# The second bias of a graph layer: from an addition on VectorE to a copy into PSUM on ScalarE

### What is the reference?

```python
h = x + segment_sum(x[src], dst, num_segments=50000)   # x: 50000 x 512, fp32; 25000 edges
h = relu(h @ W1 + b1)                                  # 512 x 512
h = relu(h @ W2 + b2)                                  # 512 x 512
y = x + h
out = (y - mean(y)) / sqrt(var(y) + 1e-5)              # over the 512 columns of each row
```

### What does the change do?

ScalarE copies `b2_all` (the second bias, the same in each partition) into the PSUM bank of the second product (`seed`), and TensorE's products of that tile all add onto what the bank holds (`start` is False for the first). VectorE's `add_bias` and its buffer `pre` are gone; its `residual` reads the PSUM bank itself and gives it free. The seeds of tiles 0 and 1 stand on ScalarE between the casts of the gathered rows and part 1 of `hidden`, those of tiles 2 and 3 behind `normalise`, which is now ahead of `more_extra`. TensorE waits for `g2_seeded` where it waited for `g2_read`. Once, ahead of all groups, TensorE runs one multiplication into each of the two banks (`g2_primed`), and ScalarE waits for them before the first group.

```diff
--- before.py
+++ after.py
@@ -147,7 +147,6 @@
         hid = sb("hid", [P, 2, TILES * P])
         hid_hi = sb("hid_hi", [P, K, TILES * P], F32R)
         hid_lo = sb("hid_lo", [P, K, TILES * P], F32R)
-        pre = sb("pre", [P, 2, D])
         stats = sb("stats", [P, TILES, 6])
         mean_var = sb("mean_var", [P, TILES, 2])
         var_eps = sb("var_eps", [P, TILES])
@@ -209,6 +208,8 @@
         hid_lo_ready = sem("hid_lo_ready")
         g2_done = sem("g2_done")
         g2_read = sem("g2_read")
+        g2_primed = sem("g2_primed")
+        g2_seeded = sem("g2_seeded")
         res_step = sem("res_step")
         norm_step = sem("norm_step")
         norm_ready = sem("norm_ready")
@@ -481,6 +482,12 @@
                 nc.scalar.activation(hid_hi[:, m, 0:c], ps_g1[m % 2][:, 0:c], ACT.Relu,
                                      bias=b1_col[:, m:m + 1]).then_inc(hid_hi_ready, 1)
 
+            def seed(g, shape, t):
+                r, n = shape
+                if t < n:
+                    act.wait_ge(g2_read, g * TILES + (t - 1 if t > 1 else 0))
+                    nc.scalar.copy(ps_g2[t % 2][0:r, :], b2_all[0:r, :]).then_inc(g2_seeded, 1)
+
             def normalise(g, shape):
                 r, n = shape
                 act.wait_ge(norm_ready, g + 1)
@@ -500,16 +507,21 @@
                 hidden(g, shape, 0)
                 if then:
                     split_gathered(first, g + 1)
+                seed(g, shape, 0)
+                seed(g, shape, 1)
                 hidden(g, shape, 1)
                 if then:
                     e0, e1 = extra_rounds(act, g + 1)
                     first_extra(e0, e1)
                 hidden(g, shape, 2)
                 hidden(g, shape, 3)
+                if not first_group:
+                    normalise(g - 1, FULL)
+                seed(g, shape, 2)
+                seed(g, shape, 3)
                 if then:
                     more_extra(e0, e1)
                 if not first_group:
-                    normalise(g - 1, FULL)
                     store(g - 1, FULL)
                 if then:
                     act.wait_ge(g1_done, g * K + K)
@@ -522,6 +534,7 @@
             more_extra(e0, e1)
             for k in range(K):
                 split_hT(0, FULL, k)
+            act.wait_ge(g2_primed, 2)
             for_groups(act, body)
             g, shape = (full, TAIL) if tail_tiles else (full - 1, FULL)
             normalise(g, shape)
@@ -726,25 +739,18 @@
 
 
 
-            def add_bias(g, shape, t):
+            def residual(g, shape, t):
                 r, n = shape
                 if t < n:
-                    dve.wait_ge(g2_done, g * TILES + t + 1)
-                    nc.vector.tensor_tensor(pre[0:r, t % 2, :], ps_g2[t % 2][0:r, :], b2_all[0:r, :],
-                                            ALU.add).then_inc(g2_read, 1)
-
-            def residual(g, shape, t):
+                    wait_alone(dve, g2_done, g * TILES + t + 1)
+                    y = rows[0:r, slot(g, t), :]
+                    nc.vector.scalar_tensor_tensor(y, ps_g2[t % 2][0:r, :], 0.0, y, ALU.max,
+                                                   ALU.add).then_inc(g2_read, 1)
+
+            def statistics(g, shape, t):
                 r, n = shape
                 if t < n:
-                    dve.wait_ge(g2_read, g * TILES + t + 1)
-                    y = rows[0:r, slot(g, t), :]
-                    nc.vector.scalar_tensor_tensor(y, pre[0:r, t % 2:t % 2 + 1, :], 0.0, y, ALU.max,
-                                                   ALU.add).then_inc(res_step, 1)
-
-            def statistics(g, shape, t):
-                r, n = shape
-                if t < n:
-                    wait_alone(dve, res_step, (g * TILES + t) * 2 + 1)
+                    wait_alone(dve, g2_read, g * TILES + t + 1)
                     nc.vector.bn_stats(stats[0:r, t, :], rows[0:r, slot(g, t), :]).then_inc(res_step, 1)
 
             def mean_and_variance(g, shape, t):
@@ -752,7 +758,7 @@
                 if t < n:
                     if t == 0:
                         dve.wait_ge(norm_ready, g)
-                    wait_alone(dve, res_step, (g * TILES + t) * 2 + 2)
+                    wait_alone(dve, res_step, g * TILES + t + 1)
                     last = nc.vector.bn_aggr(mean_var[0:r, t, :], stats[0:r, t, :])
                     if t == n - 1:
                         last.then_inc(norm_step, 1)
@@ -774,20 +780,17 @@
                     may_add(g + 1)
                     add_first(g + 1, then, 0)
                     add_first(g + 1, then, 1)
-                add_bias(g, shape, 0)
                 if then:
                     add_first(g + 1, then, 2)
                 residual(g, shape, 0)
                 if then:
                     add_first(g + 1, then, 3)
                 statistics(g, shape, 0)
-                add_bias(g, shape, 1)
                 if then:
                     first_half_extra(g + 1, then, e0, e1)
                 mean_and_variance(g, shape, 0)
                 residual(g, shape, 1)
                 statistics(g, shape, 1)
-                add_bias(g, shape, 2)
                 if then:
                     end_extra(g + 1, then, e0, e1)
                 mean_and_variance(g, shape, 1)
@@ -802,7 +805,6 @@
                 if then:
                     split_hT(g + 1, then, 2)
                     split_hT(g + 1, then, 3)
-                add_bias(g, shape, 3)
                 residual(g, shape, 3)
                 statistics(g, shape, 3)
                 mean_and_variance(g, shape, 3)
@@ -855,12 +857,15 @@
                              stop=True).then_inc(rowed, 1)
             pe.wait_ge(table_ready, 2)
             pe.wait_ge(w_ready, 1)
+            for i in range(2):
+                nc.tensor.matmul(ps_g2[i][:, :], w_hi[:, 0, 0, 0:P], w_hi[:, 0, 0, :], start=True,
+                                 stop=True).then_inc(g2_primed, 1)
 
             def product(out_, a_hi, a_lo, b_hi, b_lo, start, stop):
 
-                nc.tensor.matmul(out_, a_hi, b_hi, start=start, stop=False)
-                nc.tensor.matmul(out_, a_hi, b_lo, start=False, stop=False)
-                return nc.tensor.matmul(out_, a_lo, b_hi, start=False, stop=stop)
+                nc.tensor.matmul(out_, a_hi, b_hi, start=start, stop=False, skip_group_check=True)
+                nc.tensor.matmul(out_, a_hi, b_lo, start=False, stop=False, skip_group_check=True)
+                return nc.tensor.matmul(out_, a_lo, b_hi, start=False, stop=stop, skip_group_check=True)
 
             def aggregate(w, upto, shape, tiles):
 
@@ -915,13 +920,13 @@
                 r, n = shape
                 if t >= n:
                     return
-                pe.wait_ge(g2_read, g * TILES + (t - 1 if t > 1 else 0))
+                pe.wait_ge(g2_seeded, g * TILES + t + 1)
                 for k in range(K):
                     if t == 0:
                         pe.wait_ge(hid_lo_ready, g * K + k + 1)
                     last = product(ps_g2[t % 2][0:r, :],
                                    hid_hi[:, k, t * r:(t + 1) * r], hid_lo[:, k, t * r:(t + 1) * r],
-                                   w_hi[:, 1, k, :], w_lo[:, 1, k, :], k == 0, k == K - 1)
+                                   w_hi[:, 1, k, :], w_lo[:, 1, k, :], False, k == K - 1)
                 last.then_inc(g2_done, 1)
 
             def body(g, shape, then, first_group=False):
```

### What does the profiler show before the change?

The page is one execution under the profiler, slowest core; times in us unless marked ns, Lnnn a source line. Parts: engine busy times, 40 slices in busy tenths (PEclk is TensorE's granted clock), DMA queues, the critical chain, the costliest instruction groups (busy, mean ns, idle before and its releaser), DMA issues.

```text
span 2757.9 us, 54364 instructions
## 1 busy us (share of the span) xinstructions
PE 2631.4 (95%) x11932; PEld 2122.5 (77%) x11933; DVE 1980.8 (72%) x3951; ACT 1225.9 (44%) x2047; POOL 1404.1 (51%) x1603
## 2 busy tenths in 40 slices
PE   3479999999999999999999999999999999999998
PEld 2257777888888888888888888888888888888886
DVE  6668777777777777777777777777777777777775
ACT  2234454444444445444444444444454444444443
POOL 3447777445445455454454454454554554544543
PEclk6589999999999999999999999999999999999999
DMA  4224223232332332332322322323323223223221
GB/s 132 54 72 139 94 91 110 92 120 93 102 114 79 108 109 77 110 95 86 108 92 85 107 87 92 106 78 97 104 72 104 94 79 104 89 85 104 86 80 59
DMA packets 231366, 261.21 MB, mean 95 GB/s; under 512 B 117345, under 2 KB 117345, under 8 KB 231328
## 3 DMA queue, kind: packets, MB, share of 16 engines
q1 hardware_dynamic: 141696, 107.18, 13.2%
q10 hardware_dynamic: 51568, 102.41, 9.9%
q0 software_dynamic: 38080, 51.39, 6.7%
HBM read 231.92 MB, written 102.86 MB: 121 GB/s over the span
## 4 chain that ended last, share of the span: by engine, by line
PE 92%; issue 2%; DVE 2%; DMA 1%; POOL 1%; DVEq 0%; SPq 0%; POOLq 0%; ACT 0%; ACTq 0%
PE ps_g L861 26%; PE ps_g L862 26%; PE ps_g L863 26%; PE ps_T L899 6%; PE ps_agg L873 4%; PE ps_agg L875 4%; DMA extra_gath<-in_x,extra_row_idx 1%; POOL extra_gath L381 1%; DVE h L679 0%; DVE extra_gath_lo L666 0%; PE ps_g L846 0%; DMA following<-in_edges 0%; DVE first_onehot L631 0%; DMA first_gath<-in_x,first_row_idx 0%; SPq L315 0%
## 5 line engine op out<-in xcount | busy, mean ns | idle before, releaser
L470 ACT CAST hT_hi<-ps_T 128x512 fp32r<-128x512 f32 x392 | 210.8, 589 | 951.5 <-PE ps_T L899 951.5
L861 PE MATMUL ps_g<-w_hi,hid_hi 128*128 128x512 f32 x1564 | 629.4, 402 | 2.6 <-DVE hid_lo L724 2.6
L861 PE MATMUL ps_g<-hT_hi,w_hi 128*128 128x512 f32 x1568 | 629.0, 401 | 0.0
L862 PE MATMUL ps_g<-w_lo,hid_hi 128*128 128x512 f32 x1564 | 621.7, 397 | 0.0
L863 PE MATMUL ps_g<-hT_hi,w_lo 128*128 128x512 f32 x1568 | 621.1, 396 | 0.0
L862 PE MATMUL ps_g<-hT_lo,w_hi 128*128 128x512 f32 x1568 | 620.8, 396 | 0.0
L863 PE MATMUL ps_g<-w_hi,hid_lo 128*128 128x512 f32 x1564 | 616.8, 394 | 0.0
L724 DVE TENSOR_TENSOR hid_lo<-hid,hid_hi 128x512 fp32r<-128x512 f32 x392 | 375.6, 958 | 317.8 <-ACT hid_hi L481 280.2
L407 POOL TENSOR_TENSOR inv_std<-var_eps,minus_half 128x4 f32<-128x4 f32 x98 | 105.2, 1074 | 964.4 <-DVE var_eps L760 964.2
L390 POOL TENSOR_TENSOR gath_lo<-first_gath,gath_hi 128x512 fp32r<-128x512 f32 x388 | 575.6, 1514 | 3.9 <-ACT gath_hi L456 3.9
L381 POOL DMA_INDIRECT first_gath<-in_x,first_row_idx x392 | 407.8, 1040 | 133.8 <-issue 91.5
(11 more groups left out here) (85 smaller groups left out, 2750.2 us busy)
## 6 DMA issues: line engine op xcount, KB each, us to landing
rows<-in_x SPq DMA_DIRECT2D x97, 1024.0 KB, 5.4
out<-rows ACTq DMA_DIRECT2D x97, 1024.0 KB, 5.2
first_rec<-by_dst SPq DMA_DIRECT2D x396, 1.0 KB, 1.7
first_gath<-in_x,first_row_idx POOLq DMA_INDIRECT x392, 4.2
rows<-in_W SPq DMA_DIRECT2D x2, 1024.0 KB, 8.3
first_rec_low<-in_tile_low SPq DMA_DIRECT2D x99, 2.0 KB, 2.5
extra_rec<-by_dst SPq DMA_DIRECT2D x84, 1.0 KB
extra_gath<-in_x,extra_row_idx POOLq DMA_INDIRECT x84, 2.7
```

What stands on the lines that cost most here:

```text
L470: nc.scalar.copy(hT_hi[:, k, 0:c], ps_T[k % 2][:, 0:c]).then_inc(hT_hi_ready, 1)
L861: nc.tensor.matmul(out_, a_hi, b_hi, start=start, stop=False)
L862: nc.tensor.matmul(out_, a_hi, b_lo, start=False, stop=False)
```

### What were the times without the change?

| | |
|---|---|
| time, median of 3 runs | 2760.41 us (2758.89 to 2760.47) |
| the profiled execution | 2759.89 us, span 2757.9 us |
| mean granted TensorE clock | 0.974 of full speed |
| TensorE multiplications busy | 2631.4 us (95%) |
| VectorE busy | 1980.8 us (72%) |
| ScalarE busy | 1225.9 us (44%) |
| GpSimd busy | 1404.1 us (51%) |
| one group in the middle of the span, from part 0 of `hidden` to that of the next group (timeline, 1507.40 to 1533.47) | 26.07 us |
| share of TensorE in the chain that ended last | 92% |

### Faster or slower?

Change in run time: +0.9%.

| | before | after |
|---|---|---|
| time, median | 2760.15 us (4 runs) | 2784.36 us (2783.95 to 2786.23, 4 runs) |
| ratio to before | 1 | 1.009, 95% interval 1.0072 to 1.0107 |
| span of the profiled execution | 2757.9 us | 2784.3 us |
| one group without extra rounds | 26.07 us | 26.355 us |

What follows compares the result with a forecast made beforehand. TensorE was taken to bound the kernel, 26.07 us a group over 98 groups. 2760 plus 38 us of stalls less 2 us in extra rounds gave 2796 us, range 2776 to 2814; slower by over 0.2% had chance 0.87.

Steps and rivals of the forecast that it cites:

- two copies on ScalarE, ahead of an activation that TensorE waits for: Between casts and hidden part 1: two copies take 1.04 us, up to 1.2, against 0.70 us slack before first product part 3.
- VectorE's work was not the limit: Groups without extra rounds: TensorE multiplies without idle time, 26.07 us a group, so a shorter VectorE chain gives nothing.
- the stall per group: TensorE at first product part 3: stands 0.3 to 0.5 us in every group, 98 times 0.39, 38 us.
- The late seeds have room: The other two copies: tile 0's residual ends about 1521.4, the copy at 1522.0, the third tile's product starts at 1523.09.
- The gain of 2 us in the extra rounds: Groups with several extra rounds: VectorE starts the next round slightly sooner, taking some 2 us off 11 waits of 48.2 us.
- The strongest way to the other side: Copies ahead of hidden part 1 overlap neighbours, fit 0.70 us, no stall: 2757 us; chance of within 0.2%: 0.09.
- the VectorE addition it called worthless: Bias addition on VectorE, one per tile, about 0.69 us each: removing it gives nothing in groups without extra rounds.

### Why the forecast held in its mechanism and was 12 us too high

The forecast was 2796 us, from 0.39 us of stall in each of 98 groups, less 2 us in the groups with extra rounds of aggregation. The median measured was 2784 us, against 2760 us before.

**The main cause: two copies on ScalarE, ahead of an activation that TensorE waits for.** ScalarE works without a gap from hidden part 0 over the four casts to part 1, and part 1 must be out of its PSUM bank before TensorE can start part 3 of the first product. The two copies took 1.04 us there, the slack was 0.70 us (in the kernel before, from the end of part 1's second activation to TensorE's weight load), and TensorE stood 97 times: 0.28 us of each group's 26.355 us, 27 us in all. With both copies moved behind hidden part 2 the kernel took 2757.26 us, 27.1 us less than the changed kernel; with one moved it took 2756.96 us, and a third copy added made it 2834.93 us in one run. With the kernel before left as it was and two idle copies set at that place, the weight loader waited 43.0 us for the activation, as much as in the changed kernel, and the kernel took 2815.06 us; the rest of that is a second stall, told below.

**VectorE's work was not the limit: right.** With both early copies moved behind hidden part 2 the kernel has no VectorE addition and VectorE is busy for 1757.3 us instead of 1980.8, and the ratio to before is 0.9991 (0.9981 to 1.0001).

**The step that was mis-sized: the stall per group, 0.39 us in the sum, 0.28 us measured.** The forecast had the activation end 0.3 to 0.5 us after the time at which TensorE's next weight load began before, and charged TensorE for all of it. The first is right: the weight load began 5.59 us after the start of hidden part 0 (1447.75 less 1442.16), against 5.20 us before (1512.60 less 1507.40), 0.39 us later. But that isn't what TensorE loses. In a full stream a weight load starts 0.22 us ahead of its own multiplication (1512.60 and 1512.82), under the one that runs. After the wait the multiplication followed its load by 0.01 us (1447.75 and 1447.76). So this one came 0.18 us later than before, and the next one, whose load could not run ahead, lost another 0.10 us (1448.10 less 1442.16 is 5.94 us, against 5.66 us before, 1513.06 less 1507.40). Two lines of the kernel before:

```profile
1507.40 0.69 ACT L477 ACTIVATE hid<-ps_g,b_col 128x512 f32<-128x512 f32 x1 [2.17 <-PE ps_g L863]
...
1513.06 0.40 PE L862 MATMUL ps_g<-hT_lo,w_hi 128*128 128x512 f32 x1
```

The 0.11 us that was counted too much, times 97 groups, is 11 of the 12 us. The third copy shows the same arithmetic: its 0.52 us of extra wait cost 0.48 us.

**The late seeds have room: right.** The copy for tile 2 is done 1.05 us ahead of that tile's first multiplication (1457.09 and 1458.14), and none of TensorE's listed waits is for a seed.

**The gain of 2 us in the extra rounds: not there as described.** TensorE's 11 waits for the low parts of extra rows took 48.2 us before and 48.3 us after. The 11 first groups grew by 2.3 us in all, a little less than 11 times 0.28 us (3.1 us). What did shrink there are TensorE's 12 waits ahead of transposes for additions to `h`, from 12.1 to 10.7 us. With both early copies moved behind hidden part 2, or one of them, the medians were 2.0 and 2.3 us below that of the kernel before: a gain of the forecast size may be there, but it isn't clear of the noise.

**The strongest way to the other side, copies that overlap enough to fit into the slack, did not happen.** A copy into PSUM lasts 0.59 us on its own row and one into SBUF 0.62 us, yet both push the next instruction on by 0.52 us, the spacing of the casts. What would have fitted is one copy instead of two.

**What the forecast didn't see: the VectorE addition it called worthless holds up a second slack.** The delay of ScalarE costs 0.28 us a group without VectorE's addition and 0.58 us with it. The addition of tile 3 sits ahead of the statistics, on which GpSimd's factors wait, and behind them come GpSimd's four low parts of the gathered rows. While one of those runs, VectorE's subtraction for the hidden low part doesn't get through (1.58 us instead of 0.69), and with ScalarE late it becomes what the second product waits for. With one addition put back into the changed kernel GpSimd's low parts began 0.61 us later relative to hidden part 0, and a group took 0.04 us more; with the kernel before and two idle copies they began 0.86 us later, and it took 0.30 us more. So the addition alone brought back 0.61 of the 0.86 us, but only 0.04 of the 0.30 us; that the residual's wait for the addition's result makes the rest is argued, not shown by a run. The Trainium skill, SBUF — State Buffer, "Who interferes with whom", says that a VectorE instruction with two SBUF inputs contends with a GpSimd instruction that reads SBUF, and that the order of issue decides who blocks. The traces agree: the delayed subtraction ends 0.55 us after GpSimd's last low part, and in the kernel before each of the 104 subtractions for hidden low parts that took over 0.9 us ended 0.55 us after the end of a GpSimd low part. No run separated the port from other reasons for the two to exclude each other.

The change runs one multiplication into each seeded bank ahead of all groups. The Trainium skill, PSUM — Partial Sum Buffer, "The four PSUM rules", says that a product which doesn't start a new sum adds onto what ScalarE wrote where the written mark is set, as it is after any multiplication wrote the element, and overwrites it where the mark is clear. No run here left that multiplication out, so none shows whether it is needed. On the timing side the traces show that products onto seeded banks run at the same pace, 0.233 us a step.

### To carry to other kernels

When an operation moves to an idle engine, don't weigh that engine's busy share; look up what stands behind the new place in its queue, and compare the operation's step with the slack of the nearest result that the limiting engine waits for. Here two steps of 0.52 us met 0.70 us of slack, while ScalarE had a gap of 1.12 us two instructions later (ahead of hidden part 2) and one of 1.54 us four instructions later (ahead of part 3). And when a stall breaks into a full stream on TensorE, count from the multiplications' starts, not from the weight load's wait: 0.44 us of waiting was 0.28 us of loss.

The two gaps, in the kernel before:

```profile
1513.02 0.69 ACT L477 ACTIVATE hid<-ps_g,b_col 128x512 f32<-128x512 f32 x1 [1.12 <-PE ps_g L863]
...
1515.83 0.69 ACT L477 ACTIVATE hid<-ps_g,b_col 128x512 f32<-128x512 f32 x1 [1.54 <-PE ps_g L863]
```

### What did the hardware show beyond that?

- A short wait can leave little trace on TensorE's own row: the weight loader's 0.44 us of idle time appears as no idle time at all there, and the multiplication behind it got 0.51 us long instead of 0.40.
- Cost past a slack was almost one to one: 0.52 us more of wait cost 0.48 us a group, and between the two kernels in which VectorE's hidden low part 3 ended 0.26 us apart (one addition put back, and two idle copies in the kernel before) a group differed by 0.26 us.
- VectorE's and GpSimd's subtractions on SBUF held each other up, whichever came later. In the kernel before, VectorE's took 1.80 us instead of 0.69 where it began 0.03 us after one of GpSimd's, at no cost there. GpSimd's took 1.74 us where it began while VectorE's was under way, and 1.29 us where it was first or alone.

```profile
1514.32 1.80 DVE L724 TENSOR_TENSOR hid_lo<-hid,hid_hi 128x512 fp32r<-128x512 f32 x1 [1.70 <-ACT hid_hi L481]
...
1515.54 1.74 POOL L390 TENSOR_TENSOR gath_lo<-first_gath,gath_hi 128x512 fp32r<-128x512 f32 x1
```
